# A transformer layer kernel: queries outermost with keys, values and input resident, and the other matmuls spread between the attention steps

## The edit

The loops are turned round and the stages laid over each other.

- K, V and the normalised input of a sequence stay in SBUF (kfm, vp, lnxt). The attention units go by window of 512 queries outermost and pair of heads inside, but for the first 16 units of a sequence, which alternate between windows 0 and 1. A unit has 16 steps. A step now takes 2 chunks of keys by 256 queries, with the same number of scores. PSUM is 2 score tensors of two banks, 2 output tensors of one bank (psO) and 2 of one bank (psF) for all other matmuls.
- All other matmuls are groups in one list that is made when the program is built: K, Q, V projections, A (transpose of the attention output), Y (output projection), X and L (transposes of normalised chunks) and F (feed-forward). schedule() walks over the 1024 steps of both sequences and gives each a budget of TensorE time, which it fills with parts of groups that are ready, earliest deadline first. So the second sequence's first layer norm and projections, and the output and feed-forward parts, run between attention steps.
- In a pair of steps whose groups cost over 1.1 us by the list's own costs, the program issues both score steps, then both value steps, then the groups; elsewhere one step at a time.
- ACT does, from the fourth step on, only exponentials, until two last copies; DVE moves every group out of PSUM and does the layer norms (with bn_stats), and GpSimd the inverse square roots (power of -0.5) and the weights' loads, which cast to bf16. The weights are transposed on the host. The attention output passes through DRAM (o_b), and the second sequence's normalised input too (ln_b).
- At the start 12 chunks of the input are loaded ahead, and the first K, Q and V groups run among the transposes. After the last step the last two chunks of tokens go through the third stage alone.

The core of the diff (a helper `parts(g)` gives the number of matmuls in a group, 1 to 16, `at` its place in the list, `ready(g)` the first step at which its inputs and buffers should be there, and `lists()` its deadline; the loops on DVE, SyncE and GpSimd follow the same steps):

```diff
+NST = 16
+NG = NUN * NST
+NGL = NG - NFC * NST
+NIT = NB * NTC
+QR = 10
+TB = 9
+PACE0, PACE1, PACE2 = 25, 34, 22
 EPS = 1e-5
 SCALE = 0.125
 
...
+        self.head = [[] for _ in range(4)]
+        self.done = {}
+        self.units = [(0, w, fc) for fc in range(NFC) for w in range(2)]
+        first = [(w, fc) for k in range(4) for w, fc in ((0, 2 * k), (0, 2 * k + 1), (1, k))]
+        self.units += [(1, w, fc) for w, fc in first + [(1, fc) for fc in range(4, NFC)]]
+        for b in range(NB):
+            at = 16 + 32 * b
+            self.units[at:at] = [(b, w, fc) for w in (2, 3) for fc in range(NFC)]
...
+        for c in range(4):
+            self.head[c] = [("K", 0, 0, c)]
+            if c < 2:
+                self.head[c] += [("Q", 0, c, 0)]
+            self.head[c] += [("V", 0, 0, 2 * c), ("V", 0, 0, 2 * c + 1)]
+            for g in self.head[c]:
...
+    def cost(g):
+        return {"V": 0.12, "X": 0.06, "L": 0.06, "A": 0.06}.get(g[0], 0.216)
...
+    def budget(s):
+        return (0.6 if s < 64 else 0.5 if s < NUN // 4 * NST else 0.56 if s < NUN // 2 * NST else
+                0.72 if s < NUN // 2 * NST + 192 else 0.48 if s < NGL else 0.7)
+    def schedule(self):
+        self.wq_order = [(b, w, fc) for b in range(NB) for w in (0, 2, 3) for fc in range(NFC)]
+        want = self.lists()
+        now, left, spare, bank = None, 0.0, 0.0, [-9, -9]
+        part = 0
+        for s in range(3, NG):
+            left = min(left, 0.0) + self.budget(s)
+            if s % 2:
+                left += min(spare, 0.3)
+            while left > 0:
+                if now is None:
+                    some = [v[0] for v in want.values() if v and self.ready(v[0][1]) <= s]
+                    if not some or 2 * (bank[-2] // 2 + 1) > s:
+                        break
+                    now, part = min(some)[1], 0
+                    want[now[0]].pop(0)
+                    self.enter(now)
+                    self.fill[s].append((now, 0, 0))
+                elif not self.fill[s] or self.fill[s][-1][0] != now:
+                    self.fill[s].append((now, part, part))
+                part += 1
+                left -= self.cost(now)
+                self.fill[s][-1] = (now, self.fill[s][-1][1], part)
+                if part == self.parts(now):
+                    bank = [bank[-1], s]
+                    self.done[now] = s
+                    now = None
+            spare = max(left, 0.0)
+        assert now is None and not any(want.values()), (now, want)
...
+    ln_d = nc.dram_tensor("ln_b", [T, D], BF16).ap()
+    o_d = nc.dram_tensor("o_b", [NB * NW, D, 512], BF16).ap()
...
+    kfm = sb("kfm", [128, NFC * T], BF16)
+    vp = sb("vp", [128, NTC * 16 * 65], BF16)
     lnxt = sb("lnxt", [128, NDC * T], BF16)
...
+    psS = [pst("psS0", 1024), pst("psS1", 1024)]
+    psO = [pst("psO0", 512), pst("psO1", 512)]
+    psF = [pst("psF0", 512), pst("psF1", 512)]
...
+        def s_step(s):
+            u, sub, j = tt.step(s)
+            b, w, fc = tt.units[u]
+            ps = psS[s % 2]
+            if u == 0 and sub == 0:
+                e.wait_ge(f_ev, max(tt.at[("Q", 0, 0, 0)], tt.at[("K", 0, 0, (2 * j + 1) // 4)]) + 1)
+            elif sub == 0 and j == 0:
+                e.wait_ge(f_ev, max(tt.at[("Q", b, w, fc)], tt.at[("K", b, fc, 3)]) + 1)
+            if s >= 2:
+                e.wait_ge(p_exp, s - 1)
+            q0 = (u % QR) * 512 + sub * 256
+            for i in range(2):
+                k0 = fc * T + (2 * j + i) * 128
+                e.matmul(ps[:, i * 256:(i + 1) * 256], kfm[0:64, k0:k0 + 128],
+                         qf[0:64, q0:q0 + 256], start=(i == 0), stop=True,
+                         tile_position=(0, 0), skip_group_check=True)
+                m = e.matmul(ps[:, 512 + i * 256:512 + (i + 1) * 256], kfm[64:128, k0:k0 + 128],
+                             qf[64:128, q0:q0 + 256], start=(i == 0), stop=True,
+                             tile_position=(64, 0), skip_group_check=True)
+            m.then_inc(s_mm, 1)
+        def av_step(s):
+            u, sub, j = tt.step(s)
+            b, w, fc = tt.units[u]
+            n = s // 8
+            ps, p = psO[n % 2], pt[s % 4]
+            if s == 0:
+                e.wait_ge(ones_v, 1)
+            if j == 0 and n >= 2:
+                e.wait_ge(nrm, n - 1)
+            if u == 0 and sub == 0:
+                e.wait_ge(f_ev, tt.at[("V", 0, 0, j)] + 1)
+            elif sub == 0 and j == 0 and w == 0 and fc % 2 == 0:
+                e.wait_ge(f_ev, tt.at[("V", b, fc // 2, 7)] + 1)
+            e.wait_ge(p_exp, s + 1)
+            for i in range(2):
+                kc = 2 * j + i
+                for h in range(2):
+                    for qb in range(2):
+                        v0 = (kc * 16 + fc * 2 + h) * 65
+                        c0 = (h * 2 + qb) * 66
+                        m = e.matmul(ps[:, c0:c0 + 65],
+                                     p[:, h * 512 + i * 256 + qb * 128:
+                                       h * 512 + i * 256 + (qb + 1) * 128],
+                                     vp[:, v0:v0 + 65],
+                                     start=(kc == 0 and h == 0 and qb == 0), stop=(kc == NTC - 1),
+                                     skip_group_check=True)
+            m.then_inc(av_mm, 1)
...
+        def group(g, lo, hi):
+            gi = tt.at[g]
+            ps = psF[gi % 2]
+            if lo == 0 and gi >= 2:
+                e.wait_ge(f_ev, gi - 1)
+            if g[0] == "K":
+                _, b, fc, q = g
+                if lo == 0:
+                    e.wait_ge(m_wk, b * NFC + fc + 1)
+                    if fc == 0:
+                        ln_wait(b, q)
+                for i in range(lo, hi):
+                    dc = fc + i
+                    m = e.matmul(ps[:, :], wkb[fc % 2][:, i * 128:(i + 1) * 128],
+                                 lnxt[:, dc * T + q * 512:dc * T + (q + 1) * 512],
+                                 start=(i == 0), stop=(i == NDC - fc - 1))
...
+                _, b, p, tp = g
+                if lo == 0:
+                    e.wait_ge(ld_wv[p % 2], 16 * (b * 2 + p // 2 + 1))
+                    if p == 0:
+                        ln_wait(b, tp // 2)
+                for i in range(lo, hi):
+                    k, dc = divmod(i, NDC)
+                    t0 = dc * T + (2 * tp + k) * 128
+                    m = e.matmul(ps[:, k * 256:(k + 1) * 256], lnxt[:, t0:t0 + 128],
+                                 wvb[p % 2][:, dc * 256:(dc + 1) * 256],
+                                 start=(i == 0), stop=(dc == NDC - 1), skip_group_check=True)
...
+            elif g[0] == "A":
+                n = g[1]
+                u, sub, _ = tt.step(8 * n)
+                q0 = 2 * sub if 8 * n >= NGL else 0
+                e.wait_ge(nrm, n + 1)
+                for i in range(lo, hi):
+                    m = e.matmul(ps[:, i * 128:(i + 1) * 128],
+                                 ob[u % 2][:, (q0 + i) * 128:(q0 + i + 1) * 128], idn[:],
+                                 start=(i == 0), stop=True, skip_group_check=True)
...
+            elif g[0] == "Y":
+                _, n, half = g
+                src, q0 = aot[n % 2], 0
+                if n >= NIT - 2:
+                    src, q0 = wvb[0], (n % 2) * D
+                    if lo == 0:
+                        e.wait_ge(f_ev, tt.at[("A", NG // 8 - 1)] + 1)
+                elif lo == 0:
+                    e.wait_ge(ld_ao[n % 2], 16 * (n // 2 + 1))
+                    e.wait_ge(ld_wu, 128)
+                for i in range(lo, hi):
+                    m = e.matmul(ps[:, :], src[:, q0 + i * 128:q0 + (i + 1) * 128],
+                                 wut[:, i * D + half * 512:i * D + (half + 1) * 512],
+                                 start=(i == 0), stop=(i == NDC - 1))
...
+        def paired(s):
+            s -= s % 2
+            return s < 8 or sum((hi - lo) * tt.cost(g) for k in (s, s + 1) for g, lo, hi in tt.fill[k]) > 1.1
+        for s in range(NG):
+            if paired(s):
+                if s % 2 == 0:
+                    for k in (s + 2, s + 3):
+                        if k >= 4:
+                            s_step(k)
+                    av_step(s)
+                    av_step(s + 1)
+            else:
+                if s + 2 < NG:
+                    s_step(s + 2)
+                av_step(s)
+            if not paired(s) or s % 2:
+                for k in ((s - 1, s) if paired(s) else (s,)):
+                    for g, lo, hi in tt.fill[k]:
+                        group(g, lo, hi)
+        for g in tt.tail:
+            group(g, 0, tt.parts(g))
...
+        def exp(s):
+            e.wait_ge(s_mm, s + 1)
+            if s >= 4:
+                e.wait_ge(av_mm, s - 3)
+            e.activation(pt[s % 4][:, :], psS[s % 2][:, :], AF.Exp, scale=SCALE
+                         ).then_inc(p_exp, 1)
```

(175 more changed lines are left out.)

1131 lines of the change are left out of this document (625 added, 506 removed).

## The computation

```python
def attn(x, Wk, Wq, Wv, Wu, bu):
    b, t, e = x.shape; h = 16; s = e // h
    keys    = (x @ jnp.triu(Wk).T).reshape(b, t, h, s)
    queries = (x @ jnp.tril(Wq).T).reshape(b, t, h, s)
    values  = (x @ Wv.T).reshape(b, t, h, s)
    dot = jnp.einsum('bqhs,bkhs->bhqk', queries, keys) / math.sqrt(s)
    att = jax.nn.softmax(dot, axis=-1)
    out = jnp.einsum('bhqk,bkhs->bqhs', att, values).reshape(b, t, e)
    return out @ Wu.T + bu

def ffn(x, weight, disha):              # weight (1024, 1024), disha (64, 1024)
    pooled = x.reshape(*x.shape[:-1], x.shape[-1] // 64, 64).sum(axis=-2)
    return jnp.einsum('bsd,od->bso', x, weight) + pooled @ disha

x = x + layernorm(attn(layernorm(x), Wk, Wq, Wv, Wu, bu))     # x: (16, 2048, 1024) float32
x = x + layernorm(ffn(layernorm(x), weight, disha))
```

## Where the time went without the edit

| | |
|---|---|
| time, median of 2 runs | 1864.4 us (1862.89 to 1865.9) |
| the profiled execution: its time, and the span in its trace (slowest core) | 1862.45 us, 1860.9 us |
| spans of the 8 cores | 1850.7 to 1860.9 us |
| mean granted TensorE clock, as a share of full speed | 0.925 (slowest core) |
| busy: TensorE matmul (PE) / ACT / VectorE (DVE) | 1392.0 us (75%) / 1348.8 us (72%) / 682.4 us (37%) |
| chain that ended last, by engine | ACT 40%, PE 23%, issue 17%, DVE 17% |
| the same chain, its largest line | ACT, the exponential, 31% |
| the exponentials: 1024, busy, one, idle before them | 986.5 us, 1043 ns, 129.8 us |
| DMA | 88.24 MB, 47 GB/s over the span |

### Profiler output for the unedited kernel

How to read it: one execution, slowest core, us unless ns; L and a number is a source line. 1 busy time by engine, 2 the same in 40 slices (tenths; PEclk the granted TensorE clock), 3 DMA queues, 4 the chain that set the end, 5 groups by cost and what they waited for, 6 DMA issues and landing times.

```text
span 1860.9 us, 41797 instructions; the slowest of 8 cores (1850.7 to 1860.9 us)
## 1 busy us (share of the span) xinstructions
PE 1392.0 (75%) x15248; PEld 796.3 (43%) x15248; DVE 682.4 (37%) x1635; ACT 1348.8 (72%) x1747; POOL 19.8 (1%) x36
## 2 busy tenths in 40 slices
PE   1228999999999867777422489999999987677774
PEld 1215555555555542232122255555555555423221
DVE  3552222222222353545555422222222224534544
ACT  3445999999899974555444379999999998545553
POOL 0000000000000000000000000000000000000000
PEclk9999999999999999988755599999999999888886
DMA  5430000000000140122244200000000003302121
GB/s 143 152 115 1 2 2 2 2 2 2 2 2 2 48 146 13 69 91 80 103 151 143 78 2 2 2 2 2 2 2 2 2 2 92 114 1 91 68 91 68
DMA packets 26133, 88.24 MB, mean 47 GB/s; under 512 B 3281, under 2 KB 4817, under 8 KB 25938
## 3 DMA queue, kind: packets, MB, share of 16 engines
q1 hardware_dynamic: 21330, 68.79, 12.0%
q0 software_dynamic: 4608, 16.78, 2.2%
HBM read 68.78 MB, written 16.78 MB: 46 GB/s over the span
## 4 chain that ended last, share of the span: by engine, by line
ACT 40%; PE 23%; issue 17%; DVE 17%; DMA 1%; ACTq 1%; DVEq 1%; SPq 0%; POOL 0%; POOLq 0%
ACT pt L435 31%; PE psM L210 5%; PE psS L238 5%; PE psO L210 3%; PE psO L196 2%; PE psO L259 2%; DVE fa L588 2%; DVE jnk L589 2%; DVE xt L629 2%; ACT yt L463 2%; PE psM L259 2%; ACT psO L476 2%; DVE wc L517 2%; PE psS L371 2%; DVE xt L626 1%
## 5 line engine op out<-in xcount | busy, mean ns | idle before, releaser
L435 ACT ACTIVATE pt<-psS 128x1024 bf16<-128x1024 f32 x1024 | 986.5, 1043 | 129.8 <-PE psS L240 106.3
L238 PE MATMUL psS<-qf,kf 64*128 64x512 bf16 x1024 | 388.8, 380 | 68.6 <-ACT pt L435 66.4
L240 PE MATMUL psS<-qf,kf 64*128 64x512 bf16 x1024 | 395.4, 386 | 0.0
L354 PE MATMUL psS<-slotB,lnxt 128*128 128x512 bf16 x512 | 156.5, 474 | 100.8 <-ACT lnxt L453 100.8
L259 PE MATMUL psO<-vp,pt 128*128 128x65 bf16 x4096 | 212.0, 194 | 10.8 <-ACT pt L435 5.1
L259 PE MATMUL psM<-vp,pt 128*128 128x65 bf16 x4096 | 212.0, 195 | 9.6 <-DVE qf L541 5.9
L259 PEld LDWEIGHTS psO<-vp,pt 128*128 128x128 bf16 x4096 | 168.6, 97 | 90.2 <-issue 66.8
L259 PEld LDWEIGHTS psM<-vp,pt 128*128 128x128 bf16 x4096 | 168.4, 98 | 87.2 <-issue 66.6
L238 PEld LDWEIGHTS psS<-qf,kf 64*128 64x128 bf16 x1024 | 94.6, 93 | 140.0 <-issue 103.6
L371 PE MATMUL psS<-slotA,aofm 128*128 128x512 bf16 x512 | 129.4, 398 | 21.7 <-ACT psS L466 19.5
L354 PEld LDWEIGHTS psS<-slotB,lnxt 128*128 128x128 bf16 x512 | 57.7, 117 | 189.5 <-issue 160.1
(11 more groups left out here) (89 smaller groups left out, 1454.5 us busy)
## 6 DMA issues: line engine op xcount, KB each, us to landing
xt<-x SPq DMA_DIRECT2D x64, 512.0 KB, 4.8
out<-xt POOLq DMA_DIRECT2D x32, 512.0 KB, 3.0
wraw<-wv SPq DMA_DIRECT2D x16, 512.0 KB, 4.7
wraw<-wu SPq DMA_DIRECT2D x16, 512.0 KB, 4.2
wraw<-wf SPq DMA_DIRECT2D x16, 512.0 KB, 4.4
wraw<-wk SPq DMA_DIRECT2D x2, 512.0 KB, 6.7
wraw<-wq SPq DMA_DIRECT2D x2, 512.0 KB, 4.0
wraw<-wk SPq DMA_DIRECT2D x2, 448.0 KB, 5.0
```

What stands on the lines that cost most here:

```text
L238: e.matmul(psS[sp][:, 0:512], kf[par][0:64, kc * 128:(kc + 1) * 128], qf[par][0:64, q0:q0 + 512], start=True, stop=True, tile_position=(0, 0))
L240: e.matmul(psS[sp][:, 512:1024], kf[par][64:128, kc * 128:(kc + 1) * 128], qf[par][64:128, q0:q0 + 512], start=True, stop=True, tile_posit ...
L354: m = e.matmul(psS[1][:, half * 512:(half + 1) * 512], lnxt[:, dc * T + tc * 128:dc * T + (tc + 1) * 128], slot["B"][:, dc * D + half * 51 ...
L435: e.activation(pt[kc % 4][:, :], psS[sp][:, :], AF.Exp, scale=SCALE).then_inc(p_exp, 1)
```

## A guess before measuring

The prediction took TensorE to bound the attention steps: 1024 steps at 1.20 us, 1225 us, plus a head of about 60 us and a tail of 35 us, gave 1320 us, with a range of 1255 to 1400 us.

## Timing with the edit

The edit saved 27.9% of the run time.

The changed kernel takes 1345.26 us (median of 11 runs, 1341.89 to 1458.52) where the kernel before takes 1862.26 us (median of 10 runs, 1857.3 to 1884.27): a ratio of 0.721, 95% interval 0.7185 to 0.7235, or 517 us less. Four of the 11 runs, the longest among them, fell into a slower state of the chip, in which cores of one die show a lower granted clock; the ratio leaves them out. The profiled execution took 1344.62 us; its span is 1342.6 us, and the cores' spans are 1335.1 to 1342.6 us.

What follows compares the result with a forecast made beforehand.

Steps and rivals of the forecast that it cites:

- hiding: Around attention: nearly all of the other 745 us of 1861 us goes under the attention steps, leaving a head and tail.
- Inside the steps TensorE becomes the limit: In the attention steps: TensorE needs 1.20 us a step, above the 0.96 us of an exponential.
- The head and the tail: Outside the attention steps: about 60 us for loading the first sequence, 35 us for the last two chunks' third stage.
- What the steps cost before: Attention in the kernel before: ScalarE's exponentials and idle time before them, 1116 us together, 1.09 us a step.
- TensorE's work in the steps: In the 1024 steps: 0.49 us of spread groups plus 0.71 us of values and scores each, 1225 us.
- Waits: In the attention steps: waits for VectorE evictions and uneven filling add some time; no size given.
- save some switching: In the attention steps: pairs of steps save some switching; no size given.
- The rival: In the steps: clock falls towards 0.70, VectorE holds both PSUM buffers; 1.8 us a step, about 1940 us; slower, chance 0.02.

## Looking back

### Why the prediction was right, and which of its terms were off

The prediction was 1320 us (1255 to 1400), faster with a chance of 0.97; measured were 1345 us.

**The main cause.** The kernel got faster because the work around attention now runs between the attention steps. In the two traces the time ahead of, between and behind the two sequences' exponentials fell from 790 us (159 ahead, 382 between the sequences, 249 behind) to 89 us, and the 1024 steps grew from 1071 to 1254 us: 701 less, 183 more. With the output projection, its norms and the feed-forward matmuls put behind all steps, and no instruction of them changed, the kernel took 1908.9 us instead of 1345.3. With the weights' preparation alone taken out of the kernel before, it went from 1861.4 to 1735.6 us: that is the part of the gain, 126 us of 517, that is work removed and not work hidden. The prediction put everything down to hiding and did not part the two. At the pace that the output stage had in the kernel before, hiding it is worth an estimated 300 us (2 x 249, less the 156 us by which it lengthens the steps and the 43 us that stay behind them). The 91 us that are left, from the second sequence's first norms and projections, the shorter head and fewer instructions for statistics and copies, were not tested one by one.

**"Inside the steps TensorE becomes the limit": right.** With 2212 of its matmuls left out between the steps, and every eviction, norm and wait kept, the kernel took 1155.7 us, and a step 1.05 us instead of 1.22. So neither VectorE nor the two PSUM buffers that the matmul groups between the steps share are the limit. The Trainium skill, page "Perfetto Trace Analysis", section "Optimization Strategy", says that a kernel whose busiest engine changes from stage to stage may gain by interleaving those stages. This case's traces agree: before, VectorE was the busiest ahead of attention (76.7 of 159 us), ScalarE in it (492.6 of 534) and TensorE behind it (164.2 of 249); TensorE was busy for 75% of the span before and 91% after.

**The head and the tail, 60 and 35 us, 95 together: right in sum.** They are 46 and 43 us, 89 together. The head was 14 us shorter than predicted: in it the transfers, weights among them, ran at 236 GB/s, where the prediction had 143 for the input, and the first exponentials start before the last chunks are normalised. The tail was 8 us longer: matmuls (22.5 us) and norms on VectorE (22.7 us) mostly take turns in it, and the granted clock is down at 0.74.

**What the steps cost before: misread.** The prediction added the exponentials' busy time and all idle time in front of them, 1116 us, and took the other 745 us as what lies outside. But the idle time of that row holds the waits before the first exponential of each sequence too, some 45 us (22.9 before the second sequence's alone). By the stretches it is 1071 us inside and 790 outside. This did not touch the sum, which was built up from TensorE's work.

**TensorE's work in the steps, 1225 us: too high.** The prediction added a price for every matmul between the steps, 534 us, to 0.71 us for the scores and values of each step. Its 0.25 us for 512 columns came from a row whose matmuls ran partly at the lower clock; in the changed kernel, at full clock, 7 of them take 1.51 us in the chain of waits, 0.216 each. The Trainium skill, page "TensorE: Matmul & The Clock Gate", section "Step-by-step: what each phase is for", gives about 216 ns from one 512-column matmul to the next at full clock, and the trace agrees. Of V's 256-column matmuls 16 take 1.85 us, 0.116 each, not 0.10, and 8 transposes 0.46 us. All groups of matmuls outside attention together cost 1600 x 0.216 + 1024 x 0.116 + 640 x 0.057 = 501 us, not 534. Only 9 us of them lie in the head, as most of its groups run after the first exponential, and 15 in the tail; with 2 us for the last transposes of the first chunks, 479 us stand in the steps. A step's own scores and values take 0.68 us, not 0.71. Issuing steps in pairs saved an estimated 31 us. TensorE's work in the steps is then 1024 x 0.68 + 479 - 31 = 1144 us, an estimate, 81 less than predicted.

**Waits: named, but not priced.** The steps take 1254 us, 110 above that. TensorE waited 45 us for exponentials, though its own work is the larger: the groups are uneven, and steps without any fall back to ScalarE's pace, 0.92 us apart where their matmuls take 0.68, which the heavy steps can't make use of. The view of waits starts late by 0.07 us in such a step and by 0.16 in a pair, which makes an estimated 16 us more of waits. Waits for everything else, VectorE and DMA, are about 27 us. The rest, about 22 us, was not taken apart; the granted clock of 0.99 instead of 1.00 is in it. So it was partly luck that 1320 lies so near 1345: the head and the tail were 6 us less than predicted, the work 81 us less, and 110 us of waits and other losses had no number in the sum.

**Pairs of steps "save some switching": true on TensorE, worth nothing in the time.** A pair issues the scores of two steps, then the values of both, then their groups. With single steps in place of 153 pairs the kernel took 1346.2 us against 1345.3. TensorE's busy time rose by 22 us, but its waits for exponentials fell from 45 to 17 us: those that went had stood between the two score steps of a pair, where the second score tensor was not yet free.

**The rival, a clock that falls under dense work and VectorE's evictions that hold both buffers, so that a step takes 1.8 us:** neither happened. A step takes 1.22 us, and TensorE waits no more than 27 us in all steps for VectorE and DMA. The granted clock in the steps is 0.99. It was low where TensorE stood idle for much of the time: 0.74 in the tail (busy 22.5 of 43 us), and 0.71 in the output work that was put behind the steps (busy 312 of 764 us). The 0.70 that the prediction took for the clock of the output stage was that of a stretch in which the second sequence's first stage runs, with no matmul of the output stage; the output stages of the kernel before had 0.82 and 0.83.

### What to carry to other kernels

Where stages are bound by different engines, or by chains of small dependent steps, lay them over each other before tuning any of them: a chunk's output work that takes 24 us as a chain lengthened the attention steps by only 5.2 us when it was spread over 22 to 34 of them, with the granted clock at 0.99. To forecast such a change, add up the matmul time of the engine that will be full, with prices from rows at full clock, and then price what stops it: here the steps that are too light to fill it. A saving on the busiest engine counts only if the engine it feeds can take the new rhythm: two steps at once with two score tensors took 22 us off TensorE's busy time and added 28 us of waits for the second tensor.

### What the runs showed of the hardware that was not expected

- Going from score matmuls (64 rows of the array each, two side by side) to value matmuls (all 128 rows) costs a gap each time: the first value matmul starts 0.20 us after the last score pair (702.33 to 702.53 us), where score pairs follow each other at 0.11 us, and its weight load starts after 0.21 us without any load. The turn from groups back to scores costs about as much: 0.53 us from the start of the last two 512-column matmuls to the scores, where the two take 0.43. Two steps at once have one turn of each kind less: 0.12 us in the scores and 0.08 behind the groups, of the 0.21 us between 2.66 and 2.87.
- With most of the matmuls between the steps left out, the granted clock in the steps was 0.93 to 0.98 from stretch to stretch, though TensorE was still busy for 82% of the time and waited 117 us for exponentials in 426 short waits; with the full list it was 0.99 at 94%. So a part of what was taken off TensorE's work came back as a lower clock; how large a part was not measured.
